# Order of the lead of an attention and FFN kernel: one plain FFN tile ahead of three transposes, the spreads behind V, five maxima ahead of the first FFN tile of the ring

**Profile.** One profiled execution on the slowest core, in us unless ns is written; L12 is line 12 of the kernel. 1 busy time (PEld: TensorE's weight loads), 2 busy tenths in 40 slices (PEclk: granted clock), 3 DMA queues, 4 the chain that ended last, 5 costly groups with the idle time before them and its releaser, 6 DMA issues.

```text
span 144.0 us, 2926 instructions; the slowest of 8 cores (142.4 to 144.1 us)
## 1 busy us (share of the span) xinstructions
PE 126.4 (88%) x1134; PEld 59.8 (42%) x1134; DVE 105.8 (73%) x157; ACT 96.0 (67%) x145; POOL 66.4 (46%) x105
## 2 busy tenths in 40 slices
PE   5807979868969799899999999999899899999992
PEld 2305949637647235225222222222223223224991
DVE  5088829854996895796889989989899795452562
ACT  4025381679335786985988988988988989995000
POOL 8100000899419928936972953903996902000000
PEclk9995599999999999999999999999999999999999
DMA  3999924740289940010001001000400010011102
GB/s 82 241 379 324 324 98 154 255 93 18 36 286 191 240 201 5 0 39 0 5 0 36 0 5 36 0 11 30 73 22 19 0 36 2 5 58 38 38 17 73
DMA packets 9741, 12.49 MB, mean 87 GB/s; under 512 B 1136, under 2 KB 7040, under 8 KB 9472
## 3 DMA queue, kind: packets, MB, share of 16 engines
q1 hardware_dynamic: 9296, 11.84, 27.8%
q10 hardware_dynamic: 432, 0.47, 1.1%
HBM read 9.41 MB, written 2.89 MB: 85 GB/s over the span
## 4 chain that ended last, share of the span: by engine, by line
PE 61%; ACT 17%; issue 8%; DVE 6%; DMA 5%; ACTq 1%; POOL 1%
PE psum L955 18%; ACT probs L587 10%; PE psum L904 9%; PE psum L928 9%; PE psum L940 7%; PE psum L978 5%; DMA res<-x 5%; DVE unit_max L733 3%; PE psum L832 3%; ACT q_stack L579 3%; PE psum L861 3%; PE psum L807 3%; ACT xnT L499 2%; PE psum L819 1%; PE psum L851 1%
## 5 line engine op out<-in xcount | busy, mean ns | idle before, releaser
L733 DVE TENSOR_REDUCE unit_max<-psum 128x2 f32<-128x1024 f32 (+1 forms) x75 | 76.3, 1062 | 13.8 <-PE psum L904 13.3
L587 ACT ACTIVATE probs<-psum 128x1024 f32<-128x1024 f32 (+1 forms) x73 | 64.2, 922 | 7.2 <-PE psum L928 6.4
L955 PE MATMUL psum<-probs,v_aug 128*32 128x256 f32 x512 | 40.7, 391 | 0.5 <-ACT probs L587 0.3
L904 PE MATMUL psum<-k_stack,q_stack 51*128 51x512 bf16 x128 | 29.4, 381 | 4.1 <-ACT probs L587 3.5
L928 PE MATMUL psum<-q_stack,k_stack 51*128 51x512 bf16 x128 | 25.2, 386 | 0.2
L955 PEld LDWEIGHTS psum<-probs,v_aug 128*32 128x32 f32 x512 | 10.1, 108 | 18.2 <-issue 14.2
L928 PEld LDWEIGHTS psum<-q_stack,k_stack 51*128 51x128 bf16 x128 | 6.3, 92 | 25.5 <-issue 14.4
L425 POOL CAST neg_parts<-neg_max 128x8 bf16<-128x8 f32 x8 | 1.7, 218 | 29.2 <-DVE neg_max L740 29.2
L904 PEld LDWEIGHTS psum<-k_stack,q_stack 51*128 51x128 bf16 x128 | 8.7, 94 | 15.3 <-ACT probs L587 11.8
L553 ACT ACTIVATE gate<-psum 128x256 f32<-128x256 f32 x10 | 3.8, 382 | 11.1 <-PE psum L940 8.8
L940 PE MATMUL psum<-x_high,w_gu_high 128*128 128x256 f32 x32 | 9.8, 306 | 1.4 <-issue 1.2
(11 more groups left out here) (100 smaller groups left out, 152.5 us busy)
## 6 DMA issues: line engine op xcount, KB each, us to landing
gu<-wgu SPq DMA_DIRECT2D x10, 256.0 KB, 8.7
w_dn<-wdn SPq DMA_DIRECT2D x1, 1280.0 KB, 8.3
res<-x SPq DMA_DIRECT2D x4, 256.0 KB, 7.7
xn<-weights_by_expert SPq DMA_DIRECT2D x1, 1024.0 KB, 7.0
heads_out<-heads SPq DMA_DIRECT2D x8, 128.0 KB, 1.7
q_stack<-q_stacks SPq DMA_DIRECT2D x6, 96.0 KB, 4.3
k_stack<-k_stacks SPq DMA_DIRECT2D x12, 48.0 KB, 3.8
spread_all<-spread SPq DMA_DIRECT2D x1, 384.5 KB, 8.5
```

The lines of the kernel that those rows point to most:

```text
L587: act.activation(probs[:, i % PSLOTS, part * BLK:(part + n) * BLK], psum[:, bank:bank + n, :].rearrange("p b n -> p (b n)"), ACT.Exp, scal ...
L733: nc.vector.tensor_reduce(unit_max[:, g % 2, a * OT + qt, part:part + n, kh], psum[:, bank:bank + n, :], AX.X, ALU.max).then_inc(max_done, 1)
L904: last = nc.tensor.matmul(pb((PLACE["max", m] + e) % RING), q_stack[rows, p, t, a, qt * P:(qt + 1) * P], k_stack[rows, p, kh * BLK:(kh + 1 ...
L955: last = nc.tensor.matmul(pb(COLLECT)[h * VW:(h + 1) * VW, 0:OWN], v_aug[:, v // 2 * 2 + e, kt, :], probs[:, i % PSLOTS, h * OWN:(h + 1) * ...
```

**Old kernel.**

| What | Value |
|---|---|
| Time, median of 3 | 147.2 us (146.45 to 147.91) |
| The profiled execution's own time | 146.16 us |
| Its span (slowest core) | 144.1 us; the 8 cores lie between 142.4 and 144.1 us |
| PE busy | 126.4 us, 88% of the span |
| DVE busy | 105.8 us, 73% |
| ACT busy | 96.0 us, 67% |
| POOL busy | 66.4 us, 46% |
| Chain that ended last | PE 61%, ACT 17%, issue 8%, DVE 6%, DMA 5% |

**Task.**

```python
xn = layernorm(x)
Q = rope(xn @ Wq.T)          # 32 heads of 8
K = rope(xn @ Wk.T)          # 8 heads of 8, each used by 4 query heads
V = xn @ Wv.T
attn = softmax(Q @ K.T / sqrt(8)) @ V @ Wo.T
shared = silu(xn @ shared_gate) * (xn @ shared_up) @ shared_down   # 256 wide
probs = softmax(xn @ router_w)                                     # 8 experts, the best 2 count
routed = sum over experts of combine[e] * (silu(xn @ w_gate[e]) * (xn @ w_up[e])) @ w_down[e]
out = x + attn + shared + routed
```

**Modification.** FFN tile 0 goes ahead of the transposes of chunks 1 to 3, and its weights are loaded ahead of the rotation tables. FFN tile 1 is no longer plain: it becomes a split tile of the ring. Both spreads stand right behind the last V matmul. The rounding of the tokens (`x_high`) and its low half (`x_low`) come before the later chunks are normalised, the third part of Q moves from VectorE to GpSimd, and the second half of Q's stack is evicted by ScalarE in VectorE's place. In the ring the FFN tiles stand behind maxima 4, 6, 8, 9, 10 and 11, where they stood behind 1, 3, 5, 7, 9 and 11, and three tiles (steps 4, 10 and 16) stand between the scores, where two (4 and 12) stood.

```diff
-PLAIN = 2
-PLAIN_BANK = [1, 2]
+PLAIN = 1
+PLAIN_BANK = 2
+LEAD_FFN = (4, 6, 8, 9, 10, 11)
+LOOP_FFN = (4, 10, 16)
+COMB_AT = 5
...
-        if m == 2:
+        if m == COMB_AT:
             jobs.append(("comb", 0))
-        if m % 2 == 1 and ffn < FT:
+        if m in LEAD_FFN:
             jobs.append(("ffn", ffn))
             ffn += 1
...
-        if i % KT == KT // 2 and ffn < FT:
+        if i in LOOP_FFN:
             jobs.append(("ffn", ffn))
             ffn += 1
...
@@ SyncE
+            sp.dma_start(w_gu(0), wgu[:, 0, :, :, :]).then_inc(w_gu_in[0], 16)
             sp.dma_start(rot_q[:, :, :], ...)
             sp.dma_start(rot_k[:, :, :], ...)
-            sp.dma_start(w_gu(0), wgu[:, 0, :, :, :]).then_inc(w_gu_in[0], 16)
...
@@ GpSimd
+            pool.wait_ge(x_rounded, 1)
+            pool.tensor_tensor(x_low[:, :, :], xnT[:, :, 0:OWN], x_high[:, :, :].bitcast(F32), ALU.subtract).then_inc(x_split, 1)
...
+            pool.wait_ge(part2[0], 1)
+            pool.tensor_tensor(parts[:, 0, 2, :], rope_b[:, 0, :], parts[:, 0, 1, :], ALU.subtract).then_inc(part3[0], 1)
             router()
...
-            pool.wait_ge(part3, 2)
-            pool.wait_ge(x_rounded, 1)
-            pool.tensor_tensor(x_low[:, :, :], xnT[:, :, 0:OWN], x_high[:, :, :].bitcast(F32), ALU.subtract).then_inc(x_split, 1)
             split_weights(PLAIN, 7)
...
@@ ScalarE
             keep_turned(0)
+            act.wait_ge(turned_kept, 1)
+            act.activation(x_high[:, :, :], xnT[:, :, 0:OWN], ACT.Copy).then_inc(x_rounded, 1)
             root(1)
...
             first_part(0)
+            act.wait_ge(top_max, 1)
+            act.activation(rt[:, 1, :, :], rt[:, 0, :, :], ACT.Exp).then_inc(top_exp, 1)
             act.wait_ge(filled, 1)
...
             second_part(0)
-            act.wait_ge(top_max, 1)
-            act.activation(rt[:, 1, :, :], rt[:, 0, :, :], ACT.Exp).then_inc(top_exp, 1)
-            act.wait_ge(vr_ready, 2)
-            keep_values(V_BANK, OT, NT, KV * D)
...
             keep_gate_up(0)
-            act.activation(x_high[:, :, :], xnT[:, :, 0:OWN], ACT.Copy).then_inc(x_rounded, 1)
+            for m in range(PLAIN, PLAIN + 2):
+                round_weights(m)
+            act.wait_ge(vr_ready, 2)
+            keep_values(V_BANK, OT, NT, KV * D)
             keep_spread(q_spread, Q_SPREAD[0], q_stack[:, 0, 0, :, :], q0_kept)
-            round_weights(PLAIN)
+            keep_spread(q_spread, Q_SPREAD[2], q_stack[:, 0, 1, :, :], q1_kept)
...
-            keep_gate_up(1)
-            for m in range(PLAIN + 1, FT):
+            for m in range(PLAIN + 2, FT):
                 round_weights(m)
...
@@ VectorE
             first_rest(0)
+            invert_sum()
             rope(1)
-            third_part(0)
-            invert_sum()
             first_part()
             first_rest(1)
             second_part()
-            third_part(1)
+            third_part()
             keep_spread()
...
@@ TensorE
             for t in range(OT):
                 values(t)
+            gate_up_plain(0)
             turn_chunk(1)
             turn_chunk(2)
             turn_chunk(3)
             project_k()
             for t in range(OT, NT):
                 values(t)
-            pe.wait_ge(qk_read, 2)
-            gate_up_plain(0)
+            pe.wait_ge(gu_kept, PLAIN)
             for part in range(3):
                 spread_part(0, part)
             pe.wait_ge(qk_read, 4)
             pe.wait_ge(v_kept, 2)
-            pe.wait_ge(gu_kept, 1)
             for part in range(3):
                 spread_part(1, part)
-            pe.wait_ge(q0_kept, 1)
-            gate_up_plain(1)
```

More of the change, by code:

```diff
@@ L212, in ffn_attention @@
         q_ready, k_ready, qk_read, rope_sum = sem("q_ready"), sem("k_ready"), sem("qk_read"), sem("rope_sum")
-        part1, rest1, part2, part3 = sem("part1"), sem("rest1"), sem("part2"), sem("part3")
+        part1, rest1, part2, part3 = sem("part1"), sem("rest1"), [sem("q_part2"), sem("k_part2")], [sem("q_part3"), sem("k_part3")]
         stored = [sem("q_stored"), sem("k_stored")]
@@ L249, in free_bank @@
                             reads(kind, owner))
-            elif place == PLAIN_BANK[1]:
-                eng.wait_ge(gu_kept, PLAIN)
             elif place in Q_SPREAD[2:]:
@@ L292, in store_parts @@
             def store_parts(r, part):
-                sp.wait_ge([part1, part2, part3][part], r + 1)
+                sp.wait_ge(*((part1, r + 1), (part2[r], 1), (part3[r], 1))[part])
                 js = [j for j in range(NP) if (QPART, KPART)[r][j] == part]
@@ L468, in _ @@
                             hidden(m)
-                    elif g in (1, 2):
-                        for m in range(4 * g - 2, 4 * g + 2):
+                    elif g == 1:
+                        for m in range(2, 7):
                             hidden(m)
+                    elif g == 2:
+                        hidden(7)
                     elif g == 3:
+                        for m in range(8, FT):
+                            hidden(m)
                         weigh_experts()
@@ L507, in second_part @@
                 act.wait_ge(rest1, r + 1)
-                act.activation(parts[:, r, 1, :], rope_b[:, r, :], ACT.Copy).then_inc(part2, 1)
+                act.activation(parts[:, r, 1, :], rope_b[:, r, :], ACT.Copy).then_inc(part2[r], 1)
             def keep_values(bank, t0, t1, w):
@@ L549, in keep_gate_up @@
             def keep_gate_up(m):
-                bank = pb(PLAIN_BANK[m] if m < PLAIN else PLACE["ffn", m] % RING)
+                bank = pb(PLAIN_BANK if m < PLAIN else PLACE["ffn", m] % RING)
                 act.wait_ge(gu_ready, m + 1)
@@ L673, in second_part @@
                 dve.wait_ge(rest1, 2)
-                nc.vector.tensor_copy(parts[:, 1, 1, :], rope_b[:, 1, :]).then_inc(part2, 1)
+                nc.vector.tensor_copy(parts[:, 1, 1, :], rope_b[:, 1, :]).then_inc(part2[1], 1)
             def first_rest(r):
@@ L679, in first_rest, with third_part @@
                                         ).then_inc(rest1, 1)
[L681 to L684, removed]
+            def third_part():
+                dve.wait_ge(part2[1], 1)
+                nc.vector.tensor_tensor(parts[:, 1, 2, :], rope_b[:, 1, :], parts[:, 1, 1, :], ALU.subtract
+                                        ).then_inc(part3[1], 1)
             def keep_spread():
-                dve.wait_ge(q_spread, 1)
-                nc.vector.tensor_copy(q_stack[:, 0, 1, :, :], psum[:, Q_SPREAD[2]:Q_SPREAD[2] + 2, 0:CW]).then_inc(q1_kept, 1)
                 dve.wait_ge(spread_in, 16)
@@ L846, in spread_part @@
                     pe.wait_ge(spread_in, 16)
-                pe.wait_ge([part1, part2, part3][part], r + 1)
+                pe.wait_ge(*((part1, r + 1), (part2[r], 1), (part3[r], 1))[part])
                 for b in range(2):
@@ L860, in gate_up_plain @@
                     for k in range(KE):
-                        last = nc.tensor.matmul(pb(PLAIN_BANK[m])[:, w * OWN:(w + 1) * OWN], w_gu(m)[:, k, w, :],
+                        last = nc.tensor.matmul(pb(PLAIN_BANK)[:, w * OWN:(w + 1) * OWN], w_gu(m)[:, k, w, :],
                                                 xnT[:, k, 0:OWN], start=(k == 0), stop=(k == KE - 1))
```

**Estimate beforehand.** It took a chain of waits through transposes, K and VectorE's maxima to bound the lead, then TensorE nearly throughout. First score 0.5 us earlier plus 1.7 us for step 16 gave +1.2 us: 148.2 us, range 146.2 to 149.6.

**Outcome.** The kernel now needs 2.0% more time.

The changed kernel takes 150.38 us (median of 4 runs, 149.53 to 157.85), the kernel before beside it 147.56 us. The ratio is 1.020, with a 95% interval of 1.016 to 1.025: the change makes the kernel 2.0% slower. Two of the changed kernel's four runs, the longest among them, were disturbed on one die and are not part of the ratio, which rests on the other two (150.06 and 150.71).

What follows compares the result with a forecast made beforehand.

Steps and rivals of the forecast that it cites:

- Tile 0 ahead of the transposes: Lead, K chain: tile 0 ahead of the transposes costs its full 1.95 us, since TensorE had no gap there.
- VectorE's shorter chain and the missing second plain tile: Lead: VectorE gives back 0.69 and 0.2 us, the absent tile about 2; first maximum near 29.3, not 30.0 us.
- Five maxima in a row: Lead: removes VectorE's 1.85 us wait, so the turn comes 2.6 us earlier, near 40.7 in place of 43.28 us.
- A third tile behind the turn: Between turn and first score: three FFN tiles instead of two take back 1.64 us and half a microsecond of order.
- the forecast's half a microsecond: End of the lead: the first score comes only about 0.5 us earlier.
- The third tile between the scores: Ring, step 16: a head with a tile takes 12.3 us, one without 10.6, so it costs 1.7 us.
- The sum of +1.2 us: Whole kernel: -0.5 plus 1.7 us, less a few tenths should step 16 fill a gap at a head's border.
- the end, entered as nothing: End of the kernel: claimed to be unchanged.
- The rival named: Step-16 tile vanishes in TensorE's waits for ScalarE, turn's 2.6 us survives to first score: about 144.8 us; over 1% faster 0.14.

**Why the prediction was wrong.**

The main cause of the measured outcome: the change leaves TensorE too little work between the last V matmul and the first split tile, and its clock falls from 2.4 to 1.2 GHz there on all eight profiled cores, and once more behind the first scores on six of them. With the gaps of that stretch filled by 28 matmuls whose result is thrown away the kernel took 148.29 us, 0.4% over the kernel before (0.0 to 0.7), where the change as made was 2.0% over it. The kernel before had three of its eight profiled cores at half rate near 31 to 35 us, and none at the first scores.

Step by step, in the order of the forecast. The turn is the transpose of the first head's maxima, for which the first score waits; marks are counted from each core's first statistics, on the slowest profiled core of each kernel.

- Tile 0 ahead of the transposes costs the K chain its 1.95 us, since TensorE had no gap there: right on the slowest cores, where the first matmul of K came 1.78 us later. There the Q projection ran at half rate. On the one core of the kernel before that stayed at full clock TensorE waits 2.15 us in front of these transposes, so on such cores there was a gap.
- VectorE's shorter chain and the missing second plain tile bring the first maximum forward all the same, by 0.7 us: it came 0.51 us earlier. Right in size, though the terms do not add up to it: 1.95 less the 0.69 and 0.2 of work taken from VectorE leaves the stacks 1.06 us later and not 0 to 0.2, and they were ready 0.48 us later. The tile's absence gave 1.0 us and not about 2: from the ready stacks to the first maximum it took 0.50 us in place of 1.49.
- Five maxima in a row save 1.85 us, and the turn comes 2.6 us earlier: this step failed. The durations were taken from a TensorE at full rate. Measured, the turn came about 1.1 us earlier (33.59 against 34.71 for the end of the first head's maxima); the first tile took 2.86 us and the second 1.91, where 1.64 was used, and VectorE waited for them. With the clock held by the filled gaps, the same mark came 2.3 us earlier. The plain tile taken from in front of the first maximum had been entered only as work saved; it had also been work that TensorE did in this stretch.
- A third tile behind the turn takes back 2.1 us: right in kind. From the end of the first head's maxima to the first exponential it took 1.79 us more. With the clock held, the first exponential came 0.57 us earlier, the forecast's half a microsecond; in the changed kernel it came 0.67 us later.
- Nothing was expected between the first exponential and the next head's rows: this missed a second fall. It took about 10.9 us in place of 9.58 on six of eight cores, and 9.58 on the other two.
- The third tile between the scores costs 1.7 us: mis-sized. It measured 2.3 us in all, 0.24 for the tile moved from step 12 to 10 and 2.04 for the one at step 16. It filled no gap at the head's border.
- The sum of +1.2 us: with the lead filled, the slowest profiled core's span was 145.3 us against 144.1, also 1.2 us, and the medians were 0.5 us apart. That the two 1.2 agree is partly luck: the tiles between the scores cost 2.3 us in place of 1.7, while the arrival of the input and the end, entered as nothing, gave back 0.5. The falls come on top: 2.5 us on the slowest core (77.72 against 75.18 us at the fourth head's rows), 2.1 us in the median.
- The rival named, that the early turn survives and the third tile vanishes, met neither condition.

What is left with the gaps filled sits on the cores whose Q projection ran at half rate for about 7 us: 145.0 to 145.3 us with the 28 matmuls, 143.6 to 144.1 in the kernel before. Cores that never fell were even (medians of 141.8 and 141.6 us). How the two orders compare with the clock held in both is not shown: no matmuls were put into the kernel before, and in 21 of its 25 executions recorded beside the filled kernel the slowest core's mean clock was below 0.97, less than a long stretch in the Q projection alone brings (0.975).

What the runs say of the change's parts. Moving tile 0 back behind V, with the ScalarE order that goes with it, left the kernel at 1.6% over before, and the clock still fell on seven cores. Putting the ring's tiles back at their old places left 1.5%, with the fall on all eight. In none of the 13 executions of these two and of the changed kernel had any core a mean clock above 0.988. The new places in the lead, put into the kernel before, where plain tile 1 still stands ahead of the first maximum, were 0.5% faster (ratio 0.995, 0.991 to 1.000), with the fall on two. The three kernels with a fall on seven or eight cores share that tile 1 has left its place in front of the first maximum, but also the earlier spreads and the moved evictions, which this one has not. That tile 1 alone put back would hold the clock in the changed kernel was not tried.

The Trainium skill, TensorE: Matmul & The Clock Gate, section "A second HAM failure mode: psum-queue depth-cycling", tells of a kernel that cycles through PSUM banks, whose TensorE idles briefly but often between groups of matmuls and swings between two clock levels. By that rule a chain of short gaps is enough, and the trace agrees: the longest gap between the spreads and the first split tile was 0.95 us, on all eight cores, and the clock went to 0.50. The same page, section "What's actually happening", names 1.2 and 2.4 GHz as the two levels, and the same matmuls started 0.21 us apart at 0.50 and 0.12 us apart at 1.00.

Still open: why the second fall strikes some cores and not others. It appeared only in kernels with three tiles behind the turn (on six cores in the changed one, two with the lead filled, six with tile 0 moved back, four with one tile moved from between the scores into the filled lead, three with the new places in the kernel before) and not in the two with two tiles there. Filling the lead alone took it from six cores to two, and with matmuls put into the waits at the first scores as well no core had it. That fits thin work as a part of the cause; what aligns it isn't shown.

**What to carry to other kernels.**

A matmul that looks like work to be moved out of a stretch may be what holds TensorE's clock in it: before it is moved, add up what TensorE still does there and look at whether the granted clock of the kernel before is already below 1.00 on some cores. A forecast that takes matmul durations from a full-rate stretch needs a second price for the same stretch at half rate. Matmuls that write where nobody reads, in waits TensorE has anyway, are a quick test of this cause: if the kernel becomes faster with more work, it was the clock.

**What the hardware showed that was not expected.**

- On the changed kernel's slowest core TensorE fell to half rate near 31.0 us, after gaps of 0.28, 0.33 and 0.95 us between short groups of matmuls and within one of 0.69. From 26.0 to 29.5 us it was busy for 2.01 us, and from 29.5 to 33.0 us for 2.21. A core of the kernel before was busy for 3.14 us in the first of these stretches and for only 1.66 in the second, with a wait of 1.20 us in it, and stayed at full clock.
- A fall near the start weighs differently by what stands behind it. In the kernel with the 28 added matmuls two cores whose statistics began at 6.9 us reached the first matmul of K after 14.20 us (with a half-rate stretch of about 7 us in the Q projection) and 11.33 us (without one), 2.9 us apart. In the kernel before, two cores with statistics at 7.1 us were 1.2 us apart (12.44 us with a stretch of the same length, 11.23 with one of half that length, the earliest of that kernel). The transposes had slack there that tile 0 now fills; on the kernel's one core without any fall it shows as a wait of 2.15 us for ScalarE's normalised tokens:

```profile
15.84 1.56 PE L797 MATMUL psum<-ident,xn 128*128 128x128 f32 x12 [2.15 <-ACT xn L494]
```

- The added matmuls took nothing measurable from the stage they stand in. Eight stand ahead of the first maximum, which came at 22.84 us with them and at 22.79 without; the other twenty stand between maxima, and VectorE took nine maxima in 9.55 us without a wait.
